# A look-up and dot-product kernel: one-hots made two per instruction, with ids less one, and embeddings with two samples innermost

## The diff under test

Ids get a second copy, less one, made by VectorE; a one-hot instruction then compares both copies with one row number and so makes two neighbouring chunks' one-hots at once. ScalarE makes the last two one-hots of every table in the same way. `et` holds two neighbouring samples innermost, the order of samples is changed to suit, `z` moves into a free part of `raw` with its dense columns loaded later, and the last block uses six diagonal products where it used five. The diff, cut:

```diff
-BYACT = [1, 2] * (NS // 2)
-ACT_HOTS = [sum(BYACT[:t]) for t in range(NS)]
-DVE_HOTS = [sum(CHUNKS[:t]) - ACT_HOTS[t] for t in range(NS)]
+PAIRS_DONE = [sum(CHUNKS[:t]) // 2 - t for t in range(NS)]
 LO = 2
-LOS = [[(a, min(a + LO, CHUNKS[t])) for a in range(0, CHUNKS[t], LO)] for t in range(NS)]
-LOS_DONE = [sum(len(los) for los in LOS[:t]) for t in range(NS)]
-LOWAT = [[min(a + 1, CHUNKS[t] - BYACT[t] - 1) for a, _ in LOS[t]] for t in range(NS)]
+LOS_DONE = [sum(CHUNKS[:t]) // LO for t in range(NS)]
...
-AT = [[4 * (g - g % 4) + (g - s) % 4 * 4 + s for g in range(LANES)] for s in range(QUADS)]
+AT = [[2 * (16 * (g // 8) + (g - s) % 4 * 4 + s) + g // 4 % 2 for g in range(LANES)] for s in range(QUADS)]
 SAMPLE = [s * LANES + g for e in range(P) for s in range(QUADS) for g in range(LANES) if AT[s][g] == e]
-DIAGONALS = 5
+DIAGONALS = 6
...
-        sids = sb("sids", [TP, RAWS, BATCH], I16)
+        sids = sb("sids", [TP, RAWS, 2, BATCH], I16)
...
+        z = raw[:, 1:3, :].rearrange("p t m -> p (t m)")[:, 0:BLOCKS * ZW].rearrange("p (c k) -> p c k", k=ZW)
...
-        et = sb("et", [P, BATCH, PITCH])
-        z = sb("z", [P, BLOCKS, ZW])
+        et = sb("et", [P, BATCH // 2, PITCH, 2])
...
-            return (et[:, c * P:(c + 1) * P, slots[0]:slots[-1] + 1],
-                    emb[USE[c, g] % EBANKS][:, 0:len(slots) * P].rearrange("p (q b) -> p b q", b=P))
+            return (et[:, c * P // 2:(c + 1) * P // 2, slots[0]:slots[-1] + 1, :],
+                    emb[USE[c, g] % EBANKS][:, 0:len(slots) * P].rearrange("p (q b two) -> p b q two", b=P // 2, two=2))
...
-                    sp.dma_start(z[:, :, NPAIR:ZW], dense.rearrange("(p c) d -> p c d", c=BLOCKS)).then_inc(dense_in, 16)
...
+            sp.wait_ge(runs_used, RUNS_DONE[LAST - 1])
+            sp.dma_start(z[:, :, NPAIR:ZW], dense.rearrange("(p c) d -> p c d", c=BLOCKS)).then_inc(dense_in, 16)
...
-                nc.scalar.activation(et[:, COLS[t], SLOT[t]], look_up_bank(t), ACT.Copy
+                pairs = slice(COLS[t].start // 2, COLS[t].stop // 2)
+                nc.scalar.activation(et[:, pairs, SLOT[t], :], look_up_bank(t).rearrange("p (b two) -> p b two", two=2),
+                                     ACT.Copy
                                      ).then_inc(last_copied if t == LAST else emb_copied, 1)
 
...
+            def squares(t):
+                act.wait_ge(shifted, t + 1)
+                if t:
+                    act.wait_ge(act_hot_made, t)
+                nc.scalar.activation(square[:, :, 0:WIDTH[t]], sids[:, t % RAWS, :, COLS[t]], ACT.Square,
+                                     bias=negrow[:, KINDS.index(CHUNKS[t]), CHUNKS[t] - 2:CHUNKS[t] - 1]
+                                     ).then_inc(squared, 1)
+
             def one_hots(t):
 
-                act.wait_ge(sids_in[t], 16)
-                for i in range(BYACT[t]):
-                    ch, m = CHUNKS[t] - BYACT[t] + i, ACT_HOTS[t] + i
-                    if m == 0:
-                        act.wait_ge(warmed, 1)
-                    if m >= 2:
-                        act.wait_ge(act_hot_made, m - 1)
-                    nc.scalar.activation(square[:, m % 2, 0:WIDTH[t]], sids[:, t % RAWS, COLS[t]], ACT.Square,
-                                         bias=negrow[:, KINDS.index(CHUNKS[t]), ch:ch + 1]
-                                         ).then_inc(squared, 1)
-                for i in range(BYACT[t]):
-                    n, m = DONE[t] - BYACT[t] + i, ACT_HOTS[t] + i
-                    act.wait_ge(squared, m + 1)
-                    if n >= HOTS:
-                        act.wait_ge(runs_used, RUN_OF[n - HOTS] + 1)
-                    nc.scalar.activation(hot[:, n % HOTS, 0:WIDTH[t]], square[:, m % 2, 0:WIDTH[t]], ACT.Relu,
-                                         bias=1.0, scale=-1.0).then_inc(act_hot_made, 1)
+                n = DONE[t] - 2
+                act.wait_ge(squared, t + 1)
+                if n >= HOTS:
+                    act.wait_ge(runs_used, RUN_OF[n + 1 - HOTS] + 1)
+                nc.scalar.activation(hot[:, n % HOTS:n % HOTS + 2, 0:WIDTH[t]], square[:, :, 0:WIDTH[t]], ACT.Relu,
+                                     bias=1.0, scale=-1.0).then_inc(act_hot_made, 1)
 
...
+            act.wait_ge(warmed, 1)
             split_high(0)
+            squares(0)
             one_hots(0)
             for t in range(LAST):
+                squares(t + 1)
                 split_high(t + 1)
                 one_hots(t + 1)
...
                 dve.wait_ge(sids_in[t], 16)
-                for ch in range(CHUNKS[t] - BYACT[t]):
-                    for n, (a, b) in enumerate(LOS[t]):
-                        if ch == LOWAT[t][n]:
-                            dve.wait_ge(hi_made, HI_OF[t][a])
-                            nc.vector.tensor_tensor(
-                                lo[:, t % SPLITS, a * D:b * D], raw[:, t % RAWS, a * D:b * D],
-                                hi[:, t % SPLITS, a * D:b * D].bitcast(F32), ALU.subtract).then_inc(lo_made, 1)
-                    n = DONE[t] - CHUNKS[t] + ch
-                    if n >= HOTS:
-                        dve.wait_ge(runs_used, RUN_OF[n - HOTS] + 1)
-                    nc.vector.tensor_scalar(hot[:, n % HOTS, 0:WIDTH[t]], sids[:, t % RAWS, COLS[t]],
-                                            rowid[:, KINDS.index(CHUNKS[t]), ch:ch + 1], None,
-                                            ALU.is_equal).then_inc(hot_made, 1)
+                nc.vector.tensor_scalar(sids[:, t % RAWS, 1, COLS[t]], sids[:, t % RAWS, 0, COLS[t]], 1.0, None,
+                                        ALU.subtract).then_inc(shifted, 1)
+                dve.wait_ge(shifted, t + 1)
+                for ch in range(0, CHUNKS[t], LO):
+                    if ch < CHUNKS[t] - 2:
+                        n = DONE[t] - CHUNKS[t] + ch
+                        if n >= HOTS:
+                            dve.wait_ge(runs_used, RUN_OF[n + 1 - HOTS] + 1)
+                        nc.vector.tensor_scalar(hot[:, n % HOTS:n % HOTS + 2, 0:WIDTH[t]], sids[:, t % RAWS, :, COLS[t]],
+                                                rowid[:, KINDS.index(CHUNKS[t]), ch:ch + 1], None,
+                                                ALU.is_equal).then_inc(hot_made, 1)
+                    dve.wait_ge(hi_made, HI_OF[t][ch])
+                    nc.vector.tensor_tensor(
+                        lo[:, t % SPLITS, ch * D:(ch + LO) * D], raw[:, t % RAWS, ch * D:(ch + LO) * D],
+                        hi[:, t % SPLITS, ch * D:(ch + LO) * D].bitcast(F32), ALU.subtract).then_inc(lo_made, 1)
 
...
-                    act_ch = ch - (CHUNKS[t] - BYACT[t])
-                    if act_ch < 0:
-                        pe.wait_ge(hot_made, DVE_HOTS[t] + ch + 1)
+                    if ch < CHUNKS[t] - 2:
+                        pe.wait_ge(hot_made, PAIRS_DONE[t] + ch // 2 + 1)
                     else:
-                        pe.wait_ge(act_hot_made, ACT_HOTS[t] + act_ch + 1)
+                        pe.wait_ge(act_hot_made, t + 1)
...
-                        et[:, b:b + QUADS, :].rearrange("p b f -> p (b f)"), et[:, b:b + QUADS, 1:NF],
+                        et[:, b // 2:b // 2 + QUADS, :, b % 2].rearrange("p b f -> p (b f)"),
+                        et[:, b // 2:b // 2 + QUADS, 1:NF, b % 2],
...
-                            et[:, b, 0:ND], et[:, b, 1:NF], start=True, stop=True)
+                            et[:, b // 2, 0:ND, b % 2], et[:, b // 2, 1:NF, b % 2], start=True, stop=True)
```

More of the change, by code:

```diff
@@ L173, in build @@
         hot_made, act_hot_made, runs_used = sem("hot_made"), sem("act_hot_made"), sem("runs_used")
-        squared, warmed = sem("squared"), sem("warmed")
+        squared, warmed, shifted = sem("squared"), sem("warmed"), sem("shifted")
         emb_full, emb_copied, emb_copied_dve = sem("emb_full"), sem("emb_copied"), sem("emb_copied_dve")
@@ L191, in _ @@
                     sp.wait_ge(runs_used, RUNS_DONE[t - RAWS])
-                sp.dma_start(sids[:, t % RAWS, :], small_ids[t, :].partition_broadcast(TP)).then_inc(sids_in[t], 16)
+                sp.dma_start(sids[:, t % RAWS, 0, :], small_ids[t, :].partition_broadcast(TP)).then_inc(sids_in[t], 16)
                 for n, (a, b) in enumerate(PIECES[t]):
@@ L327, in _ @@
             nc.vector.memset(gram[:, :, :], 0.0).then_inc(gram_cleared, 1)
-            nc.vector.memset(et[:, BATCH - P:BATCH, NF:PITCH], 0.0).then_inc(et_cleared, 1)
+            nc.vector.memset(et[:, (BATCH - P) // 2:BATCH // 2, NF:PITCH, :], 0.0).then_inc(et_cleared, 1)
             dve.wait_ge(rows_made, 2 * len(KINDS))
```

## What the kernel has to compute

```python
e = jnp.stack([tbl_f[ids[:, f]] for f in range(27)], axis=1)      # 512 x 27 x 128
dot = jnp.einsum('bnd,bmd->bnm', e, e)                            # 512 x 27 x 27
z = dot.reshape(512, 27 * 27)[:, [i * 27 + j for j in range(1, 27) for i in range(j)]]
h = jnp.concatenate([z, dense_ctx], axis=1)                       # 512 x 367
h = jnp.maximum(h @ W_top1 + b_top1, 0.0)                         # 512 x 512
h = jnp.maximum(h @ W_top2 + b_top2, 0.0)                         # 512 x 256
y = h @ W_top3                                                    # 512 x 1
```

## The kernel as it stood

| what | value |
|---|---|
| time, median of 3 runs | 109.04 us (109.03 to 109.43) |
| profiled execution, its own time | 109.91 us |
| span of the profiled execution | 108.1 us |
| busy: TensorE, VectorE, ScalarE, GpSimd | 96.2, 66.2, 62.4, 69.6 us |
| granted TensorE clock, mean | 1.000 |
| copy of a small table's look-up into `et`, ScalarE L243, x11 | 1129 ns each |
| copy of a gathered group into `et`, ScalarE L248, x14 | 580 ns each |

### Its profile

How to read it: one execution, slowest core, us unless ns; L and a number is a source line. 1 busy time by engine, 2 the same in 40 slices (tenths; PEclk the granted TensorE clock), 3 DMA queues, 4 the chain that set the end, 5 groups by cost and what they waited for, 6 DMA issues and landing times.

```text
span 108.1 us, 3434 instructions
## 1 busy us (share of the span) xinstructions
PE 96.2 (89%) x1451; PEld 78.7 (73%) x1451; DVE 66.2 (61%) x174; ACT 62.4 (58%) x102; POOL 69.6 (64%) x73
## 2 busy tenths in 40 slices
PE   0079999999889999999999995999999799898992
PEld 0047678678668887886888884888898689797890
DVE  5098889999979989999999104402630073206302
ACT  5084999997998999999496036122522061503230
POOL 7787777787877778877877777777777760000000
PEclk9999999999999999999999999999999999999999
DMA  1788879998777678850112222121221211000000
GB/s 27 228 245 291 329 171 333 352 352 278 264 109 285 147 251 311 198 197 24 49 30 58 56 62 55 53 56 49 55 71 50 55 49 30 6 6 3 6 0 1
DMA packets 7746, 14.03 MB, mean 130 GB/s; under 512 B 2529, under 2 KB 4833, under 8 KB 7730
## 3 DMA queue, kind: packets, MB, share of 16 engines
q1 hardware_dynamic: 5778, 9.80, 29.0%
q0 software_dynamic: 1952, 4.00, 12.7%
HBM read 13.79 MB, written 0.00 MB: 128 GB/s over the span
## 4 chain that ended last, share of the span: by engine, by line
PE 58%; DMA 11%; DVE 10%; ACT 7%; issue 6%; SPq 6%; ACTq 0%; DVEq 0%
PE gram L463 11%; DMA raw<-in_small 11%; PE hid L490 11%; PE emb L418 8%; PE emb L423 8%; DVE hot L342 5%; PE tail L505 4%; PE emb L434 4%; PE hid L505 3%; DVE lo L336 3%; ACT hi L238 2%; PE emb L477 2%; PE tail L513 2%; PE hid L418 2%; PE hid L423 2%
## 5 line engine op out<-in xcount | busy, mean ns | idle before, releaser
L227 POOL DMA_INDIRECT got<-in_tbl,idx x61 | 67.7, 1110 | 18.5 <-issue 18.5
L342 DVE TENSOR_SCALAR hot<-sids,rowid 128x512 fp32r<-128x512 int16 (+1 forms) x86 | 37.4, 471 | 2.7 <-DMA sids<-in_small_ids 2.7
L418 PE MATMUL emb<-hot,hi 128*128 128x512 f32 x94 | 29.3, 422 | 7.3 <-ACT hi L238 6.2
L418 PEld LDWEIGHTS emb<-hot,hi 128*128 128x128 f32 x94 | 17.8, 198 | 13.6 <-issue 6.1
L423 PE MATMUL emb<-hot,lo 128*128 128x512 f32 x94 | 26.7, 402 | 0.0
L336 DVE TENSOR_TENSOR lo<-raw,hi 128x256 fp32r<-128x256 f32 x52 | 21.1, 415 | 2.9 <-ACT hi L238 2.9
L423 PEld LDWEIGHTS emb<-hot,lo 128*128 128x128 f32 x94 | 18.2, 194 | 3.9
L367 DVE STREAM_TRANSPOSE raw<-gram 128x416 f32<-128x416 f32 x8 | 4.5, 595 | 22.7 <-PE gram L463 22.7
L238 ACT ACTIVATE hi<-raw 128x1024 fp32r<-128x1024 f32 (+3 forms) x14 | 14.2, 1014 | 5.5 <-DMA raw<-in_small 5.5
L278 ACT ACTIVATE square<-hid,b1s 128x128 f32<-128x128 f32 x16 | 5.0, 364 | 17.2 <-PE hid L490 17.2
L463 PE MATMUL gram<-et 128*26 128x26 f32 x984 | 12.9, 191 | 1.9 <-DVE raw L367 1.1
(11 more groups left out here) (34 smaller groups left out, 47.9 us busy)
## 6 DMA issues: line engine op xcount, KB each, us to landing
raw<-in_small SPq DMA_DIRECT2D x7, 512.0 KB, 6.7
raw<-in_small SPq DMA_DIRECT2D x4, 640.0 KB, 6.1
sids<-in_small_ids SPq DMA_DIRECT2D x12, 128.0 KB, 4.8
got<-in_tbl,idx POOLq DMA_INDIRECT x61, 4.5
w1s<-in_w SPq DMA_DIRECT2D x1, 768.0 KB, 7.9
w2s<-in_w SPq DMA_DIRECT2D x1, 512.0 KB, 9.1
raw<-in_small SPq DMA_DIRECT2D x2, 128.0 KB, 3.9
raw<-in_small SPq DMA_DIRECT2D x1, 256.0 KB, 4.1
```

The lines of the kernel that those rows point to most:

```text
L227: pool.indirect_dma_start(got[:, sum(GATHERED[:c]) + q, :], None, tables[ORDER[q]][:, :], bass.IndirectOffsetOnAxis(idx[:, c, ORDER[q]:ORD ...
L342: nc.vector.tensor_scalar(hot[:, n % HOTS, 0:WIDTH[t]], sids[:, t % RAWS, COLS[t]], rowid[:, KINDS.index(CHUNKS[t]), ch:ch + 1], None, ALU ...
L418: nc.tensor.matmul(bank, hi[:, t % SPLITS, ch * D:(ch + 1) * D], hot[:, (DONE[t] - CHUNKS[t] + ch) % HOTS, 0:WIDTH[t]], start=(ch == 0), s ...
```

## Expected

A ring between VectorE and ScalarE was to bound the look-ups, ending them 10 us later: 108.1 + 10 in the profile, about 0.9 more in timed runs, 119 us. Predicted 119.1 us, range 116 to 122.5.

## Measured

The kernel now needs 9.5% more time.

The changed kernel takes 119.53 us (119.24 to 119.77), against 109.24 us for the kernel before in the same comparison: a ratio of 1.0948, 95% interval 1.0899 to 1.0997. Executions of one kernel fall into a faster and a slower kind, so every ratio here compares the faster ones of both kernels, while medians and ranges take in all. The profiled execution took 119.77 us, with a span of 118.0 us.

A forecast was written before the change was run, and what follows sets the result against it.

The forecast's parts named there:

- the ring: Look-ups: ScalarE's squares, its split, VectorE's one-hots and next ids less one wait on each other in turn, setting the pace.
- the shift: VectorE's instruction making a table's ids less one, after the last `lo` of the table before; estimated at 0.4 us.
- A turn of 5.2 and 6.4 us: Look-ups: one pass round the ring, with handovers, takes 5.2 us for an eight-chunk table and 6.4 for ten chunks.
- double square: ScalarE's squares of ids and ids less one, ahead of the split; 1.05 us, from the 1024-wide split less overlap.
- Paired one-hots at 0.66 us back to back: VectorE in the look-ups: an instruction making two chunks' one-hots takes 0.66 us, or 0.98 with its `lo`.
- The last table's second run ending at 71.7 us: End of the look-ups on TensorE: near 71.7 us against 61.65 before, 10 us later; what follows hardly changes.
- the 0.1 us forecast for the sixth diagonal: Last block: using six diagonal products where five were used costs about 0.1 us.
- 0.9 us between the profile's span and the timed runs: Whole kernel: timed runs take about 0.9 us more than the profile's 108.1 + 10, giving 119 us.
- Shorter copies leave the ring alone: Look-ups: copies that write pairs get shorter, but this does not change the ring.
- The time if the ring did not bind, 107.5 us: Look-ups: were turns under 4 us, TensorE would stay the bound, ending near 107.5; over 0.5% faster given 0.04.

## Afterwards

### Why the prediction was right

The change made the kernel 9.5% slower (109.24 to 119.53 us) because it closed a ring between two engines that both had run ahead of TensorE. ScalarE needs the ids less one for its squares; VectorE makes them only after the last `lo` of the table before; ScalarE now squares ahead of splitting the table; and VectorE's `lo` needs the split. One turn of the ring takes 5.2 us for a table of eight chunks and about 6.3 for one of ten, in a stage in which the kernel before, paced by TensorE, took 4.2 and 4.8. The proof is in moves that add and remove no work: with the shift issued in the middle of the table before, the changed kernel took 109.6 us, and the kernel before with only the ring added took 126.7 us, in one execution, where it takes about 110. The forecast was 119.1 us, by this mechanism.

- **That the ring would form and set the pace.** Right. VectorE waits 16.1 us for the splits where it waited 2.9, ScalarE 15.9 us for the shifts. Against the ring stood an estimate of 3.7 and 4.7 us for TensorE's matmuls of a table, without its transposes; with everything it was 4.16 and 4.83 in the kernel before.
- **A turn of 5.2 and 6.4 us.** Measured 5.21 on average over seven, and 6.25 over three (6.33, 6.34 and 6.09, the last with squares 384 wide). The parts: double square 1.06 us from its start to that of the split (forecast 1.05), split 1.04 (1.08), a `lo` with the pair behind it 1.00 (0.98). The shift was put at 0.4 us; the instruction took 0.3, and the squares began 0.31 to 0.38 after it. The ten-chunk turn was put 0.15 us too long, partly because the squares of the last table are narrower.
- **Paired one-hots at 0.66 us back to back.** Right: in the turn that begins at 30.11 us, `lo` starts 0.66 us after the pair ahead of it (33.89 to 34.55). The record of the instruction is longer, 758 ns for 1024 elements against 477 for 512. That is (758 - 477)/512 = 0.55 ns an element, where 0.51 was used. The Trainium skill's page "VectorE: DVE Perf Modes", section "What auto-detection actually checks", has an instruction with a single source, and source and destination in SBUF with outermost dimensions both even or equal, run two elements a cycle; with the 0.96 GHz that the page states this would be an estimated 0.52 ns, and the trace agrees within 0.03.
- **The last table's second run ending at 71.7 us.** It ended at 71.74, against 61.65 before, and what followed took the same time (46.3 against 46.5 us); the 0.1 us forecast for the sixth diagonal was not measured by itself. On the way table 0 was done at 9.07 (forecast 9.1) and the last shift began at 64.71 (64.7).
- **0.9 us between the profile's span and the timed runs.** Here the sum was short. The median is 1.5 us above the span of 118.0. The 0.9 set the median before against the span of another execution; that execution itself took 1.8 us more than its span.
- **Shorter copies leave the ring alone.** Right. The 11 copies of small tables fell from 1129 to 617 ns, 5.6 us of ScalarE in all, while its waits for the shift came to 15.9. In the kernel with the early shift, where the ring is open, it could count, yet that kernel is at most a little faster than the one before (109.58 beside 110.17): TensorE was already close to full in the look-ups, busy for 30.2 of the 32 us from 8 to 40 in the kernel before.
- **The time if the ring did not bind, 107.5 us.** That case had the shift and the squares handed over so early that a turn fell under 4 us. The kernel with the early shift, with a turn of 4.1 us, took 107.98, 108.55, 110.61 and 110.66 us, so the time was about right and the condition was not met in the changed kernel.

What nobody had expected is the next bound. With ScalarE's split put back ahead of its squares and nothing else changed, the kernel took 113.25 us and not 107 to 109.5: TensorE waited 3.2 us for gathered rows, and after one such wait ran at a granted clock of 0.66 for 5 us. With 12 gathers in place of 45 in blocks 1 to 3 that kernel took 107.8 us, while the changed kernel with the same cut stayed at 119.95. The gathers come late with that order (the last begins at 93.0 us) and not with the early shift (87.7 us), and their issues are longer: between 5 and 50 us GpSimd was busy for 37.1 us with 27 of them, against 35.9 with 31. Why they are longer is open.

### What to carry to other kernels

When an edit gives two engines a new value to hand over, write down for each engine what it does before it, in program order, and follow the arrows until they close. If they come back to the start, add the durations round the ring once and compare the sum with what the bounding engine needs for the same tile; engines at 60% busy are no comfort. Open such a ring by issuing the small producer earlier, in the middle of the tile before: here one instruction of 0.3 us, moved, was worth 10 us.

### What the runs showed of the hardware

- **Writing two floats per step in place of one nearly halves a strided copy.** ScalarE's copy of 512 columns into `et` took 1129 ns writing one float every 128 bytes, and 617 writing two every 256. The Trainium skill's page "Advanced Engine Details and Errata", section "SBUF Cachelines", says that SBUF has lines of 16 bytes and that at least two hits in a line are needed to hide the access; the trace agrees. The seven grouped copies of the look-up stage, which wrote four floats together before the change and eight after, went only from 582 to 573 ns, although they read PSUM one float every 512 bytes before and two together after.
- **TensorE's reads hardly minded the step of 8 bytes.** In the last block the dots took 2.01 us for 216 records before and 2.00 us for 208 after, 9.3 and 9.6 ns a record:

```profile
95.03 2.01 PE L463 MATMUL gram<-et 128*26 128x26 f32 x216
```

```profile
105.22 2.00 PE L464 MATMUL gram<-et 128*26 128x26 f32 x208
```

- **A lower clock cost nothing where TensorE waited, and time where it was the bound.** In the profile of the changed kernel the granted clock averaged 0.66 between 50 and 55 us, so part of that stretch was at 1.2 GHz; in the 5 us before it TensorE had been busy for 3.21 us. The turns there took 6.33 and 6.34 us, set by the other two engines, and in the changed kernel with fewer gathers, at a clock of 1.000, 6.34 and 6.34. In the kernel with the split put back ahead of the squares the clock was 0.66 on average between 72.5 and 77.5 us, after 7.5 us in which TensorE had been busy for 3.94; there twelve matmuls that take 1.53 us at full clock took 2.05.
